# Half of every Toeplitz load on ScalarE's queue, and matmuls on zeros ahead of the first job

## The chip, the cores and the metric

The kernel runs on the 8 cores of one Trainium2 chip. Each core takes 24 of 192 channels and shares nothing with the others. The time is the device time of the slowest core, in microseconds. Cores 0 to 3 sit on one die and cores 4 to 7 on the other. Each core has five engines with their own instruction streams: TensorE (PE, its weight loads are PEld), VectorE (DVE), ScalarE (ACT), GpSimd (POOL) and SyncE (SP), which here only issues DMAs. DMAs are issued from SP's stream and from ACT's, each with a queue of its own, and are carried out by 16 DMA engines.

## The reference

The input is 32 images of 192 channels of 56 x 56 pixels. Twice the same step is done: a group norm (32 groups of 6 channels), a depthwise convolution with stride 1 and same padding, and the sum with the step's input. The first filter is 31 x 31 with a bias, the second is 11 x 11 and computed from a few parameters.

```python
x = x + conv(group_norm(x), weight_31x31, groups=192) + bias
x = x + conv(group_norm(x), kernels_11x11(coord, radius, weights), groups=192)
```

## The kernel before, in words

**Jobs.** A job is one channel in one convolution: F0 to F23 for the first, S0 to S23 for the second. `order_of_jobs` writes their order by hand: F0 to F8 alone, then S0, F9, S1, F10, ..., alternating, F22 and F23 one behind the other, and the last seconds alone. Every engine's program is a loop over this list; one turn of it is called a pass. Group g of six channels needs its own norm: the first norm of group 1 is computed in pass 3 (`NORM1_AT`), the second norm of group 0 in pass 6 (`NORM2_AT`), and so on. A root of the variance (`root`, L695) is ScalarE's part of a norm. The normalise of the job that uses a new norm first comes behind the root in the same pass (`JUST_NORMED`); for F6 that is pass 3.

**A job.** ScalarE normalises the channel into an image (L650), VectorE transposes it (L875), GpSimd or VectorE builds differences, ScalarE rounds the operand to its high part in two pieces (L666, L676), and VectorE computes the low parts (L889, L894). TensorE then multiplies by the Toeplitz matrix of the filter (108 matmuls for an F job, 27 for an S job, all at L1054). ScalarE copies one result (L687, L689, L691: `copy_middle`), VectorE adds and transposes back, and GpSimd adds the residual (L627). This runs two to three jobs ahead of TensorE. `statistics2` (L708 to L713) is ScalarE's part of the second norm's statistics.

**Toeplitz loads.** The filter's padded taps lie in DRAM (`padded1`, written by ScalarE's queue at the start). The matrix of a channel is a pattern of shifted rows of it, loaded by four DMAs, one for each band of 16 output rows, into a tile of 128 partitions (`load_toeplitz`, issues at L492). Band 3 has 8 rows. There are `T_RING = 2` tiles for the first convolution, so load k+2 can start only when F(k) is done (`conv_done`). SyncE issues all four bands in order 0, 2, 1, 3 at that moment (L525 is its wait), and also the loads of the second convolution, the input loads (`x`, in halves of a group), and the stores of the output. One semaphore per tile counts what has landed, and TensorE waits for all four bands ahead of a job. Both tiles are cleared before the first loads, tile 0 by GpSimd and tile 1 by ScalarE (L744).

**ScalarE's pass n**, in order: `copy_middle(n)`, normalise job n+3, the two high parts of job n+2, `statistics2` of job n-1 if that is an F job, roots of norms that are due, and the normalise that waited for one. For two F jobs in a row the high part of job n+2 waits for job n to be done.

Of the kernel before, what the change touches and what calls it, by code (L numbers as in the profile page):

```python
# [9 lines left out]
F32 = mybir.dt.float32  # L10
# [5 lines left out]
B, C_ALL, H, W = 32, 192, 56, 56  # L16
C = C_ALL // CORES
# [19 lines left out]
M = 2 * H  # L37
N = W // 2 * B
JH = W // 4
# [17 lines left out]
PLACES = [0, N_OP[FIRST], 2 * N_OP[FIRST]]  # L57
# [4 lines left out]
T_RING = 2  # L62
# [28 lines left out]
def is_first(n):  # L91
    return JOBS[n][0] == FIRST


def ordinal(n):

    return JOBS[n][1] * CG + JOBS[n][2]
# [28 lines left out]

BAND_ORDER = (0, 2, 1, 3)
LATE_BLOCKS = 2  # L130
N_EARLY = EARLY_SECONDS + T_RING

# [126 lines left out]
def conv_norm_kernel(nc, x, taps1, bias, coord, radius, weight2, out):  # L259
    f1, f2 = Filter(K1, -1), Filter(K2, 0)  # L260

    with ExitStack() as ctx:
# [3 lines left out]
        def sem(name):  # L266
            return ctx.enter_context(nc.semaphore(name))
# [4 lines left out]
        x_hi = sb("x_hi", [P, N_PLACES], F32R)  # L272
        x_lo = sb("x_lo", [P, N_PLACES], F32R)
# [37 lines left out]
        toep1_zeroed = [sem(f"toep1_zeroed{k}") for k in range(T_RING)]  # L311
        toep2_zeroed = sem("toep2_zeroed")
        idle_cleared = sem("idle_cleared")
        taps_chain = sem("taps_chain")
        radius_inverted = sem("radius_inverted")
        sums1_ready = sem("sums1_ready")
# [177 lines left out]
        def load_first(queue, k, bands):  # L494
            load_toeplitz(queue, k, f1, padded1, toep1[:, k % T_RING, :], toep1_landed[k % T_RING], bands)
# [8 lines left out]
        @block.sync  # L504
        def _(sp):
            def load_x(h):
                sp.dma_start(raw_half(h), dram_half(x, h)).then_inc(x_landed[h], 16)

            def store(h, c0=0, c1=CH):
                sp.dma_start(dram_half(out, h, c0, c1), raw_half(h, c0, c1)).then_inc(out_stored[h], 16)  # L510

            sp.dma_start(spare[:, AT_WORK1:AT_PADDED2], taps1).then_inc(taps1_landed, 16)
            for h in range(2):
                load_x(h)

            for k in range(T_RING):
                sp.wait_ge(padded1_begun, 16 * 5)
                sp.wait_ge(toep1_zeroed[k], 1 + k)
                load_first(sp, k, BAND_ORDER)
            sp.wait_ge(padded1_stored, 16 * 4)  # L520

            for n in range(len(JOBS)):
                if n > 0:

                    sp.wait_ge(conv_done, n)  # L525
                    k = ordinal(n - 1)
                    if is_first(n - 1):
                        if k + T_RING < C:
                            load_first(sp, k + T_RING, BAND_ORDER)
                        if k + T_RING == C:  # L530
                            for b in range(LATE_BLOCKS):
                                sp.wait_ge(idle_cleared, b + 1)
                                load_second(sp, N_EARLY + b, BAND_ORDER)
                    elif next_in_block(k) is not None:
                        load_second(sp, next_in_block(k), BAND_ORDER)
                if n == 4:
                    sp.wait_ge(w2_lo_ready, 2)
                    for e, size in enumerate((f2.plane, size2)):
                        sp.dma_start(padded2[:, e * f2.plane:e * f2.plane + size], padded2_tile[QUARTER * e:QUARTER * e + C, 0:size]
                                     ).then_inc(padded2_stored, 16)  # L540
                if n == 5:
                    sp.wait_ge(padded2_stored, 16 * 2)
                    sp.wait_ge(toep2_zeroed, 1)

                    load_second(sp, 0, BAND_ORDER)
                if n == AT[(SECOND, 0, 0)]:
                    load_second(sp, 1, BAND_ORDER)
                for h in LOADED_AT.get(n, []):
                    if h >= X_RING:
                        sp.wait_ge(out_stored[h - X_RING], 16)  # L550
                    load_x(h)
                for h in STORED_AT.get(n, []):
                    if h < X_HALVES - 1:
                        sp.wait_ge(residual_added, AT[(SECOND, h // 2, CH * (h % 2) + CH - 1)] + 1)
                        store(h)

            for h in range(X_HALVES):
                if AT[(SECOND, h // 2, CH * (h % 2) + CH - 1)] + 2 >= len(JOBS):
                    for c in range(CH):
                        sp.wait_ge(residual_added, AT[(SECOND, h // 2, CH * (h % 2) + c)] + 1)  # L560
                        store(h, c, c + 1)
            for h in range(X_HALVES):
                late = AT[(SECOND, h // 2, CH * (h % 2) + CH - 1)] + 2 >= len(JOBS)
                sp.wait_ge(out_stored[h], 16 * (CH if late else 1))

        @block.gpsimd
        def _(pool):
# [31 lines left out]
            nc.gpsimd.memset(rows1[:, :, K1 * f1.cell:], 0.0).then_inc(rows_zeroed, 1)  # L599
            nc.gpsimd.memset(toep1[:, 0, :].bitcast(F32), 0.0).then_inc(toep1_zeroed[0], 1)  # L600
            pool.wait_ge(toep1_zeroed[0], 1)
            nc.gpsimd.memset(padded2_tile, 0.0)
            nc.gpsimd.memset(spare[both, AT_WORK2:AT_SUMS2], 0.0).then_inc(area2_zeroed, 1)
            pool.wait_ge(area2_zeroed, 1)
# [34 lines left out]
        def _(act):  # L639
# [38 lines left out]
            def copy_middle(n):  # L678
                conv, g, c = JOBS[n]
                act.wait_ge(middle_done, n + 1)  # L680
                if n >= Y_RING:

                    act.wait_ge(residual_added, n - Y_RING + 1)
                bank = banks(n)[0]
                if conv == FIRST:
                    k = g * CG + c
                    nc.scalar.activation(p2_odd(n), acc[:, bank, 0:JQ * B].rearrange("p (k b) -> p k b", b=B), ACT.Identity,  # L687
                                         bias=bias_all[:, k:k + 1])
                    nc.scalar.activation(middles(n), acc[:, banks(n)[1], 0:JH * B], ACT.Copy).then_inc(middle_copied, 1)  # L689
                else:  # L690
                    nc.scalar.activation(p2(n), acc[:, bank, 0:JH * B], ACT.Copy).then_inc(middle_copied, 1)  # L691

            def root(f):
                act.wait_ge(var_ready, f + 1)
                nc.scalar.activation(small[:, 5:6], small[:, 4:5], ACT.Sqrt).then_inc(std_ready, 1)  # L695
# [45 lines left out]
            def clear_block1(part):  # L741
                size = f1.block // 2
                zeros = bass.AP(xt, AT_EVEN * B, [[N_T * B, P], [0, size]])
                nc.scalar.activation(toep1[:, 1, part * size:(part + 1) * size], zeros, ACT.Copy).then_inc(toep1_zeroed[1], 1)  # L744
# [6 lines left out]
            clear_block1(0)  # L751
            store_taps1(T_RING, C, padded1_stored)
            clear_block1(1)
            root(0)
            for n in range(AHEAD):
                normalise(n)
# [17 lines left out]
            def high_taps2():  # L774
# [2 lines left out]
                act.wait_ge(sums2_ready, 2)  # L777
                nc.scalar.activation(rows2_part(0).bitcast(F32R)[:, :, :, f2.D:f2.L], sums2, ACT.Copy).then_inc(w2_hi_ready, 1)

            for n in range(len(JOBS)):  # L780
                copy_middle(n)
                if n + AHEAD + 1 not in JUST_NORMED:
                    normalise(n + AHEAD + 1)
                high_inner(n + AHEAD)
                high_outer(n + AHEAD)
                if n > 0 and is_first(n - 1):
                    statistics2(n - 1)
                for norm in NORMS_AT[n]:
                    root(NORMS.index(norm))
                if n + AHEAD + 1 in JUST_NORMED:  # L790
                    normalise(n + AHEAD + 1)
                if n == 1:
                    lay_taps2()
                if n == 2:
                    high_taps2()
                if n == LAST_FIRST:

                    act.wait_ge(conv_done, FIRST_JOBS[-2] + 1)
                    for b in range(LATE_BLOCKS):
                        nothing = bass.AP(xt, AT_EVEN * B, [[N_T * B, P], [0, f2.block]])  # L800
                        nc.scalar.activation(toep1[:, 0, b * f2.block:(b + 1) * f2.block], nothing, ACT.Copy).then_inc(idle_cleared, 1)
# [227 lines left out]
        def _(pe):  # L1029
            pe.wait_ge(acc_zeroed, 1)  # L1030

            def matrix(n, k, part):

                f = f1 if is_first(n) else f2
                if is_first(n):
                    tile, block, at = toep1, f1.block, (ordinal(n) % T_RING) * f1.block
                else:
                    b = second_block(ordinal(n))
                    tile, block, at = (toep2, f2.block, b * f2.block) if b < T_RING else (toep1, f1.block, (b - T_RING) * f2.block)
                return bass.AP(tile, at + f.slot(k) * f1.slab + part, [[T_RING * block, P], [2, M]])  # L1040
# [116 lines left out]
```

## Time and profile before

| | us |
|---|---|
| median of 3 runs | 551.23 (550.16 to 552.3) |
| the profiled execution | 550.95 |
| its span on the slowest core (3) | 549.4 |
| span of core 5, the slowest of the other die | 548.0 |
| TensorE busy, core 3 | 437.8 (80%) |
| VectorE busy | 422.8 (77%) |
| GpSimd busy | 361.6 (66%) |
| ScalarE busy | 269.0 (49%) |

The profile is of one execution of the program on all cores. The span is the time from a core's first instruction to its last; the device time is a little longer. Busy times are sums over a core's instructions. The chain of waits follows back from the last instruction to what released it. All times in rows are microseconds from the start of the core's span.

### The profile page before, as it was taken

How to read it: one execution, taken by the hardware profiler on the slowest of the kernel's cores; microseconds unless marked ns; L12 is line 12 of the kernel's file. 1: busy time of each engine (PE TensorE's matmuls, PEld its weight loads, DVE VectorE, ACT ScalarE, POOL GpSimd, SP SyncE). 2: the span in 40 equal slices, each digit the busy share in tenths (PEclk: the TensorE clock that was granted, in tenths of full speed). 3: DMA queues.
4: the chain of work that ended last, by engine and by line, in shares of the span. 5: the costliest groups of instructions: out<-in, count | busy, mean ns of one | idle time of the engine just before them, and what ended most of it. 6: DMA issues, size and time to landing. Idle time of an engine off the chain costs nothing.

```text
span 549.4 us, 9436 instructions; the slowest of 8 cores (542.2 to 549.4 us)
## 1 busy us (share of the span) xinstructions
PE 437.8 (80%) x3240; PEld 416.9 (76%) x3240; DVE 422.8 (77%) x527; ACT 269.0 (49%) x405; POOL 361.6 (66%) x226
## 2 busy tenths in 40 slices
PE   0049588969579979969979998879969988976873
PEld 0049588969569969959969998769969988965763
DVE  5786857767765968888888899698798756778884
ACT  4444154447455635355446561653655545734430
POOL 7685674366627668297397779289379785536663
PEclk9999888979798979997999999889979997996998
DMA  7797999897997999996993999985995990351522
GB/s 205 210 200 179 232 167 181 153 200 141 202 183 128 187 215 161 163 237 194 167 186 75 240 222 194 175 205 101 148 151 103 244 152 1 72 164 27 154 102 100
DMA packets 127071, 89.56 MB, mean 163 GB/s; under 512 B 69152, under 2 KB 124576, under 8 KB 125008
## 3 DMA queue, kind: packets, MB, share of 16 engines
q1 hardware_dynamic: 126456, 87.67, 80.5%
q10 hardware_dynamic: 568, 1.29, 0.7%
q8 instruction: 26, 0.43, 0.4%
q14 instruction: 21, 0.17, 0.1%
HBM read 76.47 MB, written 12.47 MB: 162 GB/s over the span
## 4 chain that ended last, share of the span: by engine, by line
PE 29%; DVE 17%; issue 14%; POOL 13%; DMA 12%; SPq 8%; ACT 5%; POOLq 1%; DVEq 0%; ACTq 0%
PE acc L1054 29%; DMA toep<-padded 10%; SPq L492 8%; DVE x_lo L894 4%; POOL xt L620 4%; POOL xt L613 3%; DVE xt L875 3%; POOL xt L617 2%; DVE acc L909 2%; POOL raw L627 2%; ACT x_hi L676 2%; DVE x_lo L889 2%; POOL xt L618 2%; DMA padded<-raw 1%; DVE part L865 1%
## 5 line engine op out<-in xcount | busy, mean ns | idle before, releaser
L1054 PE MATMUL acc<-x_hi,toep 128*112 128x224 f32 (+3 forms) x2160 | 428.5, 300 | 104.1 <-DMA toep<-padded 65.0
L1054 PEld LDWEIGHTS acc<-x_hi,toep 128*112 128x112 f32 x2160 | 350.7, 195 | 120.9 <-issue 113.0
L1054 PE MATMUL acc<-x_lo,toep 128*112 128x224 f32 (+3 forms) x1080 | 324.2, 300 | 0.0
L1054 PEld LDWEIGHTS acc<-x_lo,toep 128*112 128x112 f32 x1080 | 210.8, 195 | 3.8
L627 POOL TENSOR_TENSOR raw<-yt,raw 128x896 f32<-128x896 f32 x48 | 132.9, 2769 | 35.6 <-DVE yt L920 35.6
L894 DVE TENSOR_TENSOR x_lo<-xt,x_hi 128x1536 fp32r<-128x1536 f32 (+1 forms) x48 | 102.3, 2131 | 19.0 <-ACT x_hi L676 18.9
L613 POOL TENSOR_TENSOR xt<-xt 128x960 f32<-128x960 f32 x22 | 49.7, 2258 | 101.4 <-DVE xt L875 101.4
L676 ACT ACTIVATE x_hi<-xt 128x1536 fp32r<-128x1536 f32 (+1 forms) x48 | 59.8, 1247 | 78.0 <-POOL xt L618 62.8
L620 POOL TENSOR_TENSOR xt<-xt 128x960 f32<-128x960 f32 x24 | 54.2, 2257 | 37.3 <-DVE xt L875 37.3
L650 ACT ACTIVATE images<-raw,norm 128x896 f32<-128x896 f32 x48 | 55.5, 1157 | 39.0 <-DVE xt L875 26.8
L909 DVE TENSOR_TENSOR acc<-acc,yt 128x896 f32<-128x896 f32 x48 | 52.1, 1085 | 27.6 <-PE acc L1054 25.3
L889 DVE TENSOR_TENSOR x_lo<-xt,x_hi 128x768 fp32r<-128x768 f32 (+1 forms) x48 | 56.3, 1172 | 19.2 <-ACT x_hi L666 19.2
L875 DVE STREAM_TRANSPOSE xt<-images 128x960 f32<-128x960 f32 x48 | 56.2, 1171 | 8.2 <-ACT images L650 5.9
L920 DVE STREAM_TRANSPOSE yt<-acc 128x896 f32<-128x896 f32 x48 | 53.0, 1105 | 3.7
L666 ACT ACTIVATE x_hi<-xt 128x768 fp32r<-128x768 f32 (+1 forms) x48 | 34.4, 717 | 40.2 <-PE acc L1054 20.7
L713 ACT ACTIVATE unread<-raw,part 96x896 bf16<-96x896 f32 (+1 forms) x48 | 41.1, 856 | 2.8
L617 POOL TENSOR_TENSOR xt<-xt 128x512 f32<-128x512 f32 x22 | 35.2, 1601 | 0.0
L618 POOL TENSOR_TENSOR xt<-xt 128x512 f32<-128x512 f32 x22 | 33.3, 1516 | 0.0
L708 ACT ACTIVATE unread<-raw 128x896 bf16<-128x896 f32 x24 | 22.6, 941 | 18.7 <-POOL raw L627 18.7
L901 DVE TENSOR_TENSOR yt<-acc,yt 128x448 f32<-128x448 f32 x24 | 14.8, 618 | 19.8 <-ACT yt L689 11.2
L615 POOL TENSOR_TENSOR xt<-xt 128x512 f32<-128x512 f32 x22 | 28.4, 1292 | 0.0
L865 DVE BATCH_NORM_STATS2 part<-raw 128x6 f32<-128x448 f32 (+1 forms) x48 | 26.5, 605 | 0.0
(70 smaller groups left out, 187.2 us busy)
## 6 DMA issues: line engine op xcount, KB each, us to landing
toep<-padded SPq DMA_DIRECT2D x24, 828.0 KB
toep<-padded SPq DMA_DIRECT2D x24, 702.0 KB
toep<-padded SPq DMA_DIRECT2D x24, 558.0 KB
raw<-x SPq DMA_DIRECT2D x8, 1344.0 KB, 11.8
out<-raw SPq DMA_DIRECT2D x7, 1344.0 KB, 5.7
toep<-padded SPq DMA_DIRECT2D x48, 117.0 KB
toep<-padded SPq DMA_DIRECT2D x24, 207.0 KB
toep<-padded SPq DMA_DIRECT2D x24, 94.5 KB
```

Source lines behind the costliest of these rows:

```text
L613: nc.gpsimd.tensor_tensor(outer_differences(), shifted_even(), repeated_odd(), ALU.subtract).then_inc(xd_ready, 1)
L617: nc.gpsimd.tensor_tensor(*inner_differences(1), ALU.subtract)
L620: nc.gpsimd.tensor_tensor(outer_differences(), repeated_odd(), shifted_even(), ALU.subtract).then_inc(xd_ready, 1)
L627: nc.gpsimd.tensor_tensor(rows, y_tile(n).rearrange("p (j h e) -> p h j e", h=HB, e=2), rows, ALU.add).then_inc(residual_added, 1)
L650: nc.scalar.activation(image[:, :, 1:1 + W], raw_rows(g, c), ACT.Identity, bias=norm[:, g % 2, 0:1], scale=norm[:, g % 2, 1:2]).then_inc(x ...
L676: nc.scalar.activation(high_part, source, ACT.Copy).then_inc(hi_outer_ready, 1)
L875: nc.vector.transpose(transposed(), image.rearrange("p h (j e) -> p j h e", e=2)[:, :, ::-1, :]).then_inc(xt_ready, 1)
L889: nc.vector.tensor_tensor(low_part, source, high_part.bitcast(F32), ALU.subtract).then_inc(lo_inner_ready, 1)
L894: nc.vector.tensor_tensor(low_part, source, high_part.bitcast(F32), ALU.subtract).then_inc(lo_outer_ready, 1)
L909: common = nc.vector.tensor_tensor(outer(n), outer(n), p2(n).unsqueeze(1).to_broadcast([P, 2, JH * B]), ALU.add)
L920: nc.vector.transpose(y_tile(n).rearrange("p (i s b) -> p s i b", s=2, b=B), outer(n).rearrange("p s (i b) -> p s i b", b=B)).then_inc(ima ...
L1054: last = nc.tensor.matmul(dst, matrix(n, w, part), src[:, cols].rearrange("p (j b) -> p j b", b=B), start=(m == matrices[0][0] and part == ...
```

## The change

It has two parts. First, bands 2 and 3 of each load of the 31x31 Toeplitz matrix are issued from ScalarE's stream, on its queue: those of load 0 behind its clear of the second tile, those of load k+2 at the head of the pass that follows F(k)'s, behind a wait for F(k) to be done. SyncE issues bands 0 and 1 (load 1 whole), and the loads of the second convolution as before. Second, TensorE runs 22 matmuls of 112 x 224 on zeros ahead of job 0, once the first transpose is done; GpSimd clears their operands. Their result is never read.

```diff
+WARM_UP = 22
+
 BAND_ORDER = (0, 2, 1, 3)
+LOW_BANDS, HIGH_BANDS = (0, 1), (2, 3)
...
-                load_first(sp, k, BAND_ORDER)
+                load_first(sp, k, BAND_ORDER if k else LOW_BANDS)
...
-                            load_first(sp, k + T_RING, BAND_ORDER)
+                            load_first(sp, k + T_RING, LOW_BANDS)
...
+            nc.gpsimd.memset(x_hi[:, PLACES[2]:PLACES[2] + JH // 2 * B].bitcast(F32), 0.0).then_inc(idle_place_zeroed, 1)
+            nc.gpsimd.memset(x_lo[:, PLACES[2]:PLACES[2] + M].bitcast(F32), 0.0).then_inc(idle_place_zeroed, 1)
...
             clear_block1(1)
+            act.wait_ge(padded1_begun, 16 * 5)
+            act.wait_ge(toep1_zeroed[0], 1)
+            load_first(act, 0, HIGH_BANDS)
             root(0)
...
+            def reload_high(n):
+
+                k = ordinal(n) + T_RING
+                if is_first(n) and k < C:
+                    act.wait_ge(conv_done, n + 1)
+                    if k == T_RING:
+                        act.wait_ge(padded1_stored, 16 * 4)
+                    load_first(act, k, HIGH_BANDS)
+
             for n in range(len(JOBS)):
+                if n > 0:
+                    reload_high(n - 1)
                 copy_middle(n)
...
+            pe.wait_ge(idle_place_zeroed, 2)
+            pe.wait_ge(xt_ready, 1)
+            for k in range(WARM_UP):
+                nc.tensor.matmul(acc[0:M, 7, 0:JH // 2 * B], x_lo[:, PLACES[2]:PLACES[2] + M], x_hi[:, PLACES[2]:PLACES[2] + JH // 2 * B],
+                                 start=True, stop=True)
```

## Rows read from the trace of the kernel before

**Rows 1.** The list of cores: span and mean granted clock.
```profile
core 3: 549.4 us, clock 0.926
core 5: 548.0 us, clock 0.802
```
**Rows 2.** TensorE's waits, core 3, then core 5: total, times, longest.
```profile
PE acc L1054 <- DMA toep<-padded: 65.0, 8, 35.6
PE acc L1054 <- DMA toep<-padded: 54.2, 6, 35.4
```
**Rows 3.** The chain, core 3, around load 5: start, duration, what.
```profile
98.14 0.58 SPq L492
...
114.19 25.31 PE acc L1054 x216
```
**Rows 4.** The chain, core 5, load 5 and the piece from F8 on.
```profile
99.12 0.58 SPq L492
...
115.19 26.86 PE acc L1054 x216
...
163.87 51.16 PE acc L1054 x376
```
**Rows 5.** Timeline of TensorE, core 3: start, duration, in brackets the idle time before.
```profile
114.19 0.50 PE L1054 MATMUL acc<-x_hi,toep 128*112 128x224 f32 x1 [4.82 <-DMA toep<-padded]
...
196.56 0.69 PE L1054 MATMUL acc<-x_hi,toep 128*112 128x448 f32 x1 [3.60 <-DMA toep<-padded]
```
**Rows 6.** DMA issues: count, KB each (bands 1, 2, 0, x, band 3).
```profile
toep<-padded SPq DMA_DIRECT2D x24, 828.0 KB
toep<-padded SPq DMA_DIRECT2D x24, 702.0 KB
toep<-padded SPq DMA_DIRECT2D x24, 558.0 KB
raw<-x SPq DMA_DIRECT2D x8, 1344.0 KB, 11.8
...
toep<-padded SPq DMA_DIRECT2D x24, 207.0 KB
```
**Rows 7.** Timeline of ScalarE, core 3.
```profile
15.65 3.56 ACT L744 ACTIVATE toep<-xt 128x4032 fp32r<-128x4032 f32 x1 [0.89 <-issue]
...
72.81 0.87 ACT L771 ACTIVATE raw<-raw 32x66 f32<-32x66 f32 x4
...
109.18 0.20 ACT L695 ACTIVATE small<-small 32x1 f32<-32x1 f32 x1 [5.45 <-DVE small L834]
111.51 1.15 ACT L650 ACTIVATE images<-raw,norm 128x896 f32<-128x896 f32 x1 [2.13 <-DVE norm L848]
...
267.69 0.20 ACT L695 ACTIVATE small<-small 32x1 f32<-32x1 f32 x1 [8.03 <-DVE small L834]
...
306.74 0.95 ACT L708 ACTIVATE unread<-raw 128x896 bf16<-128x896 f32 x1 [2.68 <-POOL raw L627]
```
**Rows 8.** Timeline of ScalarE, core 5.
```profile
112.46 1.15 ACT L650 ACTIVATE images<-raw,norm 128x896 f32<-128x896 f32 x1 [2.13 <-DVE norm L848]
...
154.16 1.16 ACT L650 ACTIVATE images<-raw,norm 128x896 f32<-128x896 f32 x1 [2.11 <-DVE norm L848]
```
**Rows 9.** Stretches, core 3: length, busy by engine, granted clock, DMA share, GB/s.
```profile
10.00:15.00 5.00, 0.00 (x0) 0.00 (x0) 4.52 (x4) 3.56 (x1) 1.40 (x23) 1.00 0.85 307
35.63:41.13 5.50, 5.50 (x29) 5.50 (x30) 4.67 (x7) 2.53 (x3) 4.28 (x5) 1.00 1.11 206
41.13:49.70 8.57, 8.57 (x83) 8.57 (x82) 3.37 (x3) 2.90 (x4) 5.56 (x4) 1.00 0.94 215
104.00:110.00 6.00, 5.37 (x52) 5.20 (x50) 5.15 (x12) 0.20 (x1) 0.99 (x1) 1.00 1.20 208
196.50:201.70 5.20, 5.14 (x14) 4.45 (x15) 2.81 (x2) 1.48 (x2) 4.78 (x2) 0.50 1.15 204
```
**Rows 10.** The stretch of F5 on core 5.
```profile
115.20:129.40 14.20, 14.20 (x110) 14.20 (x111) 9.02 (x9) 8.46 (x13) 11.13 (x7) 0.74 1.03 175
```
**Rows 11.** Timeline of VectorE, core 3: the first transpose.
```profile
27.13 1.18 DVE L875 STREAM_TRANSPOSE xt<-images 128x960 f32<-128x960 f32 x1 [1.35 <-ACT images L650]
```

More of the change, by code:

```diff
@@ L313, in conv_norm_kernel @@
         idle_cleared = sem("idle_cleared")
+        idle_place_zeroed = sem("idle_place_zeroed")
         taps_chain = sem("taps_chain")
```

## The prediction

> **What bounds the kernel now.** First the list of cores [rows 1]: the time is that of the slowest core, and two stand within 1.4 us of each other, core 3 (549.4 us, clock 0.926) and core 5 (548.0 us, clock 0.802), one on each die. Both have to be followed. Then the waits of TensorE [rows 2]: the largest on either core is for a Toeplitz load, 65.0 us in 8 waits and 54.2 us in 6, more than half of it ahead of job 0. The rest falls in the first 200 us, where nearly every job is a 31x31 one (F0 to F9 below, with S0 and S1 of the second convolution among the last) and needs a whole load. The chain shows the pattern [rows 3, 4]: F3 ends, SyncE begins to issue load 5 (98.14 on core 3, 99.12 on core 5), and F5 starts at 114.19 and 115.19: 16.05 and 16.07 us. In between TensorE has done F4 and then stood idle, 4.82 us on core 3 [rows 5]. From 163.87 core 5 runs 51.16 us without a hole [rows 4]: F8, S0, F9, S1, F10. What delays F8 there delays all that follows. After some 215 us VectorE, GpSimd and ScalarE set the pace.
>
> **The change, part by part.** With F(k) done, bands 0 and 1 of load k+2 (558 + 828 = 1386 KB) still go out on SyncE's queue at once; bands 2 and 3 (702 + 207 = 909 KB) [rows 6] only when ScalarE reaches the head of its next pass. The wait added there, for F(k)'s end, costs nothing by itself: the copy queued behind it waits for a later event of TensorE. What counts is when ScalarE gets there, and what issuing takes.
>
> *Issuing.* 0.58 us for one [rows 3], 1.2 us for two, 22 times. In an ordinary pair of passes ScalarE has a hole of 2.68 us ahead of 306.74 [rows 7], which hides it; without that cover it would be 1.2 us a pair. Behind the root at 267.69 [rows 7] and its like in the next group the issue is followed without a hole by a copy, a normalise and two high parts that VectorE soon takes. Both paid whole are 2.4 us, both hidden 0; I take 1.0.
>
> *Load 5, the term that decides.* ScalarE's pass 3 ends with the square root of the norm of the second group and the normalise of F6; only then comes pass 4 with bands 2 and 3 of load 5. The root comes at 109.18, after 5.45 us of waiting for VectorE, and the normalise ends at 111.51 + 1.15 = 112.66 [rows 7], 14.5 us behind F3's end; on core 5 at 112.46 + 1.15 = 113.61 [rows 8], 14.5 us as well. Then the transfer: in 104 to 110 us the rate is 208 GB/s [rows 9], so 909 KB take 4.4 us and a whole load of 2295 KB 11.0 of its 16.05 us, which leaves some 5 us of issuing, latency and gaps, 4.4 to 5 with a shorter load. Alone that is 14.5 + 4.4 + 4.4 = 23.3 us, 7.3 later than now. But F4 ended at 114.19 - 4.82 = 109.37, so bands 0 and 1 of load 6 (6.7 us) and the first small load of the other queue are under way. Shared evenly, they cost the 4.4 us of bands 2 and 3 once more: 11.7 later. No row has two streams of Toeplitz packets side by side, so I take the middle of the ends: 9.5 us later.
>
> The Trainium skill (DMA: Bandwidth & Descriptors, Queues, rings and completion order) has each DMA engine go round-robin between the queues that it has work for. By that rule the upper end would hold, and the total would be 2.2 us higher.
>
> *The other early loads.* Load 3: the head of pass 2 comes at 72.81 + 0.87 = 73.7 [rows 7], and 73.7 + 8.8 = 82.5; F3 now starts at about 85, since x and load 2 keep the DMA engines busy: 0, ends -2.5 and +2. Loads 2, 4 and 6: their bands 2 and 3 go out a few us late, but the job ahead of each (F1 aside, which has x behind it) has longer to run: 0. Load 7 is issued some 6 us late, behind high parts and statistics, and 6 + 8.8 = 14.8 is still inside 16; but the x load (1344 KB [rows 6], 6.5 us at 208 GB/s), so far behind it in one queue, now stands beside its bands 2 and 3: 0, up to +5.
>
> *F8.* On core 5 it starts at 163.87, 34.5 us behind F5's end (129.4, [rows 4, 10]), kept back by load 8. The head of pass 7, again behind a root and a normalise, is at 154.16 + 1.16 = 155.3 [rows 8], 25.9 us behind F5's end; with 8.8 that is 34.7: +0.2. But F7, itself held no longer than before and started later, now ends close to it, and then F8 does not start at the low clock: F5, started low, took 14.2 us at mean clock 0.74 [rows 10]; both jobs of the piece from 115.19 took 26.86 [rows 4], so the second 12.7. That gives 1.5 back. Together -1.3, ends -3 and +5.
>
> *S1.* On core 3 it waits 3.60 us for its own small load [rows 5], which stands behind all of load 10, and then runs 5.2 us at granted clock 0.50 [rows 9]. Now two bands less stand ahead of it: up to 3.6 + 2.6 = 6.2 us back. On core 5 that hole is not there [rows 4]: 0.
>
> *Job 0.* The 22 matmuls wait for the first transpose, which ends at 28.31 [rows 11]. At the slow pace (29 in 5.50 us from 35.63 on, against 83 in the next 8.57; the clock column reads 1.00 in both, the pace does not [rows 9]) they take 4.2 us and end at 32.5, before load 0 is there: they cost nothing. If the full clock were kept, the 29 would take 29 x 8.57/83 = 3.0 us [rows 9], 2.5 us less. But TensorE then idles 3.1 us again, and the nearest row, the idle time of 3.60 us ahead of S1 [rows 5], was followed by clock 0.50 [rows 9]. I take 0, ends -2.5 and 0. Bands 2 and 3 of load 0 go out at 15.65 + 3.56 = 19.2 [rows 7], behind ScalarE's clear, while SyncE goes on to load 1: some of load 1 may slip ahead, or the two queues fill the engines sooner: 0, ends -1.5 and +1.5. GpSimd's two memsets lie ahead of small tap arithmetic that no early job needs: 0.
>
> **Sum.** Core 5: 548.0 + 9.5 - 1.3 + 1.0 = 557.2. Core 3: 549.4 + 9.5 - 1.3 - 6.2 + 1.0 = 552.4. So core 5 becomes the slowest. Around the span lie 550.95 - 549.4 = 1.55 us, which gives 558.75 for the profiled execution; the median of the runs shown, 551.23, is 0.3 above its 550.95. Predicted: **559.0 us**.
>
> **Rivals.**
> *Absorbed.* Load 5's late bands move alone (+7.3), load 3 lands early (-2.5), F8 takes its lower end (-3) and the issues are hidden: 548.0 + 1.8 + 1.55 = 551.4, no change. For it speaks the idle share of all engines; against it, that the chain on core 5 has no hole behind F8.
> *Two queues move small packets faster.* In 10 to 15 us, with both queues at work, the rate was 307 GB/s [rows 9], against 208 with one queue of Toeplitz packets. F2, F3, F7 and F8 wait for loads. At 250 GB/s a load takes 9.2 instead of 11.0 us: 4 x -1.8, and load 5's late bands cost 7.3 - 0.8 = 6.5: 548.0 - 7.2 + 6.5 - 1.3 + 1.55 = 547.6, faster. It decides from about 230 GB/s on. Against it: what moved in that stretch were few large transfers. The Trainium skill (DMA: Bandwidth & Descriptors, Rules for kernel authors) says that spreading DMAs over issuing engines does not raise bandwidth and saves only issue time. By that rule this rival falls.
> *x ahead.* The x load runs wholly in front of load 7's late bands, and sharing gives load 5 its upper end: 548.0 + 11.7 + 5 + 1.0 + 1.55 = 567.3. An even split between the queues speaks against so much.
>
> **How the numbers follow.** A measurement of this kernel can tell about 0.5% (2.8 us) from no change, 548.4 to 554.0. The forecast has 0.60, some 0.03 of it below 554.0; absorbed 0.18; faster queues 0.15; x ahead 0.07. That is slower 0.64, same 0.21, faster 0.15. The likeliest case's own range, from its ends for load 5 and job 0, is 554 to 563; reaching to the others until 2 in 10 are out gives 549 to 567.
>
> **What would show it.** Right: bands 2 and 3 of load 5 are issued behind the normalise of F6; F5 starts 23 to 28 us behind F3's end; core 5 is the slowest; S1 waits no longer on core 3; F0 begins at the slow pace. Wrong: F5 starts within 20 us of F3's end; the rate is clearly above 208 GB/s where both queues carry Toeplitz packets; or ScalarE's high parts after 215 us come late enough to hold VectorE by over 1 us a pair.

## The result and the profile after

| | before | after |
|---|---|---|
| median of 4 runs, us | 551.24 (550.16 to 552.3) | 568.12 (566.73 to 568.92) |
| ratio, 95% interval | | 1.0304 (1.0274 to 1.0333) |
| the profiled execution, us | 550.95 | 567.62 |
| its span on the slowest core, us | 549.4 (core 3) | 566.1 (core 7) |

The change costs 3.0%, 9 us more than the 559.0 forecast and just above the range. The list of cores after (span, mean granted clock), which answers to [rows 1]:

```profile
core 3: 563.3 us, clock 0.927
core 5: 561.6 us, clock 0.923
core 7: 566.1 us, clock 0.930
```

Core 5 ran at clock 0.80 in the profile before and at 0.92 here, and so did the rest of its die (cores 4 to 7). Core 3 is at 0.93 in both, so the terms are best compared on core 3.

TensorE's waits for a Toeplitz load after, core 3, then core 5 (total, times, longest), against [rows 2]:

```profile
PE acc L1080 <- DMA toep<-padded: 52.2, 7, 13.4
PE acc L1080 <- DMA toep<-padded: 53.2, 7, 13.4
```

This looks like less than the 65.0 and 54.2 before, and is more. Before, 35.6 us of core 3's total was the wait ahead of F0. Now most of that stands under the 22 matmuls' own wait for VectorE, and 5.1 us is left here. Without F0's share the loads cost 29.4 us before and 47.1 now: 17.7 more.

The chain of waits on core 5 around loads 5 and 7 (start, duration, what), against [rows 4] and [rows 8]:

```profile
109.82 0.21 ACT small L701
112.15 0.04 ACT images L656
112.22 0.61 ACTq L496
112.86 11.46 DMA toep<-padded
124.45 14.10 PE acc L1080 x108
142.72 0.62 ACTq L496
143.37 19.73 DMA toep<-padded
```

This is the forecast path for load 5: root, normalise, and only then ScalarE issues bands 2 and 3 (ACTq). F3 ended at 96.5. So the issue came 15.7 us behind it (14.5 were forecast) and F5 began 27.9 us behind it (23 to 28 were forecast). Core 5 is the extreme: over the eight cores F5 begins 23.7 to 27.9 us behind F3's end, median 25.1, against 15.6 to 16.1 before. The next step was not forecast: load 7's late bands, issued at 142.72, take 19.73 us.

The first matmul of F2, F5, F7 and F16 on core 7 after, with the idle time ahead of it in brackets:

```profile
75.46 0.50 PE L1080 MATMUL acc<-x_hi,toep 128*112 128x224 f32 x1 [12.71 <-DMA toep<-padded]
...
127.53 0.50 PE L1080 MATMUL acc<-x_hi,toep 128*112 128x224 f32 x1 [9.88 <-DMA toep<-padded]
...
162.52 0.50 PE L1080 MATMUL acc<-x_hi,toep 128*112 128x224 f32 x1 [10.25 <-DMA toep<-padded]
...
339.74 0.50 PE L1080 MATMUL acc<-x_hi,toep 128*112 128x224 f32 x1 [8.06 <-DMA toep<-padded]
```

The same for F2, F5 and F7 in the kernel before:

```profile
64.72 0.50 PE L1054 MATMUL acc<-x_hi,toep 128*112 128x224 f32 x1 [4.47 <-DMA toep<-padded]
...
109.42 0.36 PE L1054 MATMUL acc<-x_hi,toep 128*112 128x224 f32 x1 [1.23 <-DMA toep<-padded]
...
139.10 0.50 PE L1054 MATMUL acc<-x_hi,toep 128*112 128x224 f32 x1 [2.52 <-DMA toep<-padded]
```

F2 and F7 wait 8 us longer each, F5 9, and F16, which had not waited at all, 8. Core 7's clock was 0.81 before and 0.93 after, so part of this is that jobs became shorter. On core 3, with equal clocks, F2 waits 6.41 and then 13.36, F5 4.82 and 9.55, F7 6.15 and 11.62, F16 nothing and 4.91, and F10 nothing and 3.95. F2, F7, F10 and F16 have something in common: an x load or a store (1344 KB each, [rows 6]) stands on SyncE's queue while their late bands stand on ScalarE's.

The load of F16 in the chain of core 7:

```profile
312.50 0.61 ACTq L496
...
313.13 26.47 DMA toep<-padded
...
339.74 5.33 PE acc L1080 x33
```

909 KB took 26.5 us. On SyncE's queue stood a store, the loads of an S job and an x load:

```profile
314.53 0.35 SPq L514 DMA_DIRECT2D out<-raw  x1
314.97 3.53 SPq L496 DMA_DIRECT2D toep<-padded  x4
324.51 0.34 SPq L511 DMA_DIRECT2D raw<-x  x1
```

The packets that each queue moved (q1 is SyncE's, q10 ScalarE's) show why. This is core 7, 152 to 153 us, an x load on q1 and load 7's band 2 on q10 (packets, MB, share of the DMA engines):

```profile
DMA packets 73, 0.42 MB, mean 420 GB/s; under 512 B 0, under 2 KB 36, under 8 KB 36
...
q1 hardware_dynamic: 37, 0.40, 104.9%
q10 hardware_dynamic: 36, 0.02, 7.6%
```

The same view of 56 to 64 us, Toeplitz bands on both queues:

```profile
DMA packets 2516, 1.56 MB, mean 195 GB/s; under 512 B 646, under 2 KB 2515, under 8 KB 2515
...
q10 hardware_dynamic: 1210, 0.73, 40.9%
q1 hardware_dynamic: 1305, 0.82, 40.1%
```

A packet here is what the profile counts as one. With small packets on both queues each gets about half. Beside x each queue again sends the same number of packets, 37 and 36, but one of x's carries 10.8 KB (0.40 MB in 37) and one of band 2 some 0.6 KB (0.73 MB in 1210 of this kind). ScalarE's queue then moves 0.02 MB in a microsecond, a twentieth of what SyncE's moves. A microsecond later x is through, and the same load has the engines almost to itself:

```profile
q10 hardware_dynamic: 298, 0.19, 71.9%
q1 hardware_dynamic: 17, 0.02, 13.3%
```

The queues share by turns of packets and not by bytes. The Trainium skill (DMA: Bandwidth & Descriptors, Queues, rings and completion order) says that a DMA engine drains a whole packet, typically some 9 to 17 descriptors, from one queue before it switches to the next. The trace agrees that turns go by count, 37 against 36; whether one turn is one of the profile's packets or several, these counts do not show.

### The profile page after: what moved, and what is told of

Its sections match the earlier page's. It is cut to its first block, busy times and chain, and to the rows that moved or that the text cites. A ratio compares the mean times of both kernels' runs of the same rounds, so it can differ in the third digit from the quotient of the medians.

```text
span 566.1 us, 9509 instructions; the slowest of 8 cores (552.8 to 566.1 us)
## 1 busy us (share of the span) xinstructions
PE 432.3 (76%) x3262; PEld 411.0 (73%) x3262; DVE 422.2 (75%) x527; ACT 267.6 (47%) x405; POOL 361.2 (64%) x228
## 4 chain that ended last, share of the span: by engine, by line
POOL 19%; issue 18%; DMA 18%; DVE 16%; PE 15%; ACT 9%; ACTq 3%; POOLq 1%; DVEq 0%
DMA toep<-padded 17%; PE acc L1080 15%; POOL xt L626 5%; POOL xt L619 4%; DVE xt L895 4%; POOL raw L633 3%; POOL xt L623 3%; POOL xt L624 3%; DVE x_lo L914 3%; ACT x_hi L682 3%; ACTq L496 2%; DVE acc L929 2%; DVE x_lo L909 1%; ACT unread L714 1%; ACT x_hi L672 1%
## 5 line engine op out<-in xcount | busy, mean ns | idle before, releaser
L1080 PE MATMUL acc<-x_hi,toep 128*112 128x224 f32 (+3 forms) x2160 | 419.7, 295 | 97.9 <-DMA toep<-padded 51.8
L1080 PEld LDWEIGHTS acc<-x_hi,toep 128*112 128x112 f32 x2160 | 343.0, 191 | 115.4 <-issue 108.1
L1080 PE MATMUL acc<-x_lo,toep 128*112 128x224 f32 (+3 forms) x1080 | 319.1, 295 | 0.0
L1080 PEld LDWEIGHTS acc<-x_lo,toep 128*112 128x112 f32 x1080 | 206.4, 191 | 3.6
L626 POOL TENSOR_TENSOR xt<-xt 128x960 f32<-128x960 f32 x24 | 54.2, 2257 | 37.2 <-DVE xt L895 37.0
```

Of the source, the lines that this page charges most:

```text
L626: nc.gpsimd.tensor_tensor(outer_differences(), repeated_odd(), shifted_even(), ALU.subtract).then_inc(xd_ready, 1)
L1080: last = nc.tensor.matmul(dst, matrix(n, w, part), src[:, cols].rearrange("p (j b) -> p j b", b=B), start=(m == matrices[0][0] and part == ...
```

## The experiments

Two theories stood against each other. *Lateness*: the late bands cost because ScalarE issues them behind other work of its pass. *Company*: they cost because the x load on the other queue takes nearly all bytes while they are under way. Each can be had without the other. The expectations call the first the theory of the place and the second that of sharing. Times are medians in us; the kernel before stood at 551.15, 551.56 and 552.11 in the three sets.

### The two parts of the change

The first kernel has the bands without the warm-up, the second the warm-up without the bands.

```diff
-            for k in range(WARM_UP):
-                nc.tensor.matmul(acc[0:M, 7, 0:JH // 2 * B], ...
```


> The change without its matmuls on zeros and without their two memsets: bands 2 and 3 go out on ScalarE's queue as in the change. If the 17 us lie in the loads (where they go out, and what moves beside them), this is as slow as the whole change, 567 to 569 us. If the matmuls ahead of job 0 or their clock cost anything, it comes out 1 us or more below 567.

568.33, ratio 1.0294 (1.0246 to 1.0343): the whole cost is here.

> The matmuls on zeros alone, all loads on SyncE's queue as before. Theory: they end some 3 us before load 0 lands, F0 still begins at the slow pace (14.0 us for F0), and the time is that of before, 550.7 to 551.8 us. Rival: the clock is kept and F0 takes 11.3 us: 548.5 us.

551.9, ratio 1.0004 (0.9981 to 1.0028). TensorE on core 7 of the changed kernel, warm-up and first matmul of F0:

```profile
28.38 4.42 PE L1055 MATMUL acc<-x_hi,x_lo 128*112 128x224 f32 x22 [28.38 <-DVE xt L895]
37.39 0.50 PE L1080 MATMUL acc<-x_hi,toep 128*112 128x224 f32 x1 [4.59 <-DMA toep<-padded]
```

The stretch from there (length, busy by engine, granted clock, DMA share, GB/s):

```profile
37.39:43.00 5.61, 5.61 (x30) 5.61 (x31) 4.88 (x6) 3.39 (x3) 2.77 (x3) 0.50 1.04 189
```

TensorE idles 4.59 us behind the warm-up, and F0 begins at 0.50, the 1.2 GHz level, as [rows 9] had its pace. A longer warm-up, without the bands, closes the hole:

```diff
-WARM_UP = 22
+WARM_UP = 60
```


> All loads on SyncE's queue as before; 60 matmuls on zeros instead of 22. They begin at 28.3 us, and at the slow pace for the first ones and the full pace for the rest they last till 36 to 38, about when load 0 lands (35.5). If the clock is kept, F0 takes 11.3 instead of 14 us at the cost of up to 2 us of later start: total 549 to 551. If zeros do not raise the clock, all 60 take 11 us, F0 starts at 39.7 or later and the total is 555.

551.74, ratio 0.9999 (0.9976 to 1.0023). F0's stretch on core 7:

```profile
37.50:48.80 11.30, 11.30 (x110) 11.30 (x109) 6.62 (x8) 5.30 (x6) 7.39 (x6) 1.00 1.00 211
```

Now F0 runs at the full clock and takes 11.3 us, not some 14. But the 60 matmuls end 0.9 us after load 0 has landed (36.6), and that landing was itself later than in the profile before. As a median over cores F0 ends at 48.4, against 48.3. A warm-up sized to end as the load lands was not tried.

### Which loads

Late bands on ScalarE's queue for loads 0 to 10 only, then for 11 to 23 only, both without warm-up.

```diff
-                            load_first(sp, k + T_RING, LOW_BANDS)
+                            load_first(sp, k + T_RING, LOW_BANDS if k + T_RING <= 10 else BAND_ORDER)
...
-                if is_first(n) and k < C:
+                if is_first(n) and k <= 10:
```


> Bands 2 and 3 of loads 0 to 10 on ScalarE's queue, those of loads 11 to 23 on SyncE's as before; no matmuls on zeros. On core 3 the end of F10 moved by 13.8 us from before to the change (215.8 to 229.6) and the end of the last job by 13.9. If all is lost in the early loads, this takes 564 to 567 us, nearly all of the change's loss. If the late loads take a half (by load 16, for which F16 waited 8.1 us on core 7), it takes 559 to 562.

563.88, ratio 1.0234 (1.0187 to 1.0281).

> Bands 2 and 3 of loads 11 to 23 on ScalarE's queue, those of loads 0 to 10 on SyncE's as before; no matmuls on zeros. By the theory that the issues hide in ScalarE's idle time and load 16 is the one place where a job waits: 552 to 557 us, with F16 waiting for its load. If the issues themselves hold ScalarE's work back (1.4 us in each of 13 passes), 560 or more without such a wait.

554.43, ratio 1.0061 (1.0035 to 1.0088). Most of the cost is in the loads up to 10, those of the first 215 us, but the late loads, which the forecast gave nothing beyond the issuing, have a share. F16 on core 5 of this kernel:

```profile
326.76 0.50 PE L1067 MATMUL acc<-x_hi,toep 128*112 128x224 f32 x1 [5.17 <-DMA toep<-padded]
```

Three of eight cores wait 5 to 7 us there and the slowest core is one of them. F23's wait, which ends with a copy by ScalarE, grew too: from 4.0 to 4.3 us on cores 0 to 3 before to 5.3 to 5.8 us on all cores.

### Lateness and company apart

*prompt*: in passes 0 to 6 ScalarE issues the late bands where it has just waited for F(n) anyway, ahead of high part, statistics, root and normalise.

```diff
-                if n > 0:
+                if n > 0 and n - 1 not in PROMPT:
                     reload_high(n - 1)
...
                 high_inner(n + AHEAD)
+                if n in PROMPT:
+                    reload_high(n)
```


> As the change without matmuls on zeros, but in passes 0 to 6 ScalarE issues bands 2 and 3 of load k+2 right behind the first high part of job k+2, which waits for F(k)'s end anyway, instead of at the head of the next pass, where they stood behind statistics, a root and a normalise. Theory of the place: F5 then starts 17 to 19 us behind F3's end instead of 26 to 27, and with F3, F7 and F8 also earlier the total falls to 556 to 560 us. Theory of sharing (an urgent load loses to whatever moves on the other queue, x and the next load's bands 0 and 1): only the loads that stand beside nothing gain, F2 still waits some 12 us, and the total stays at 561 or more.

559.81, ratio 1.012 (1.0062 to 1.0178).

*x_after*: the late bands as in the change, but SyncE issues an x load only once the newest Toeplitz load has landed.

```diff
+                    last = max(k for k in range(C) if AT[(FIRST, k // CG, k % CG)] <= n or k < T_RING or FIRST_JOBS[k - T_RING] < n)
+                    sp.wait_ge(toep1_landed[last % T_RING], 16 * BANDS * (last // T_RING + 1))
                     load_x(h)
```


> As the change without matmuls on zeros, but SyncE issues each x load only when the newest Toeplitz load has landed, so x never moves beside bands 2 and 3. Theory of sharing: F2 starts some 5 to 8 us earlier, F7 and F10 gain a few us each, total 558 to 563. Theory of the place: F5 is still 26 us behind F3's end, x costs little, total 565 to 568.

568.36, ratio 1.0306 (1.0281 to 1.033): nothing gained, where company was expected to give 5 to 10 us back.

*prompt_x_after* has both edits.

> Both edits together: prompt issue in passes 0 to 6, and x behind the Toeplitz load that has landed. If place and x are the two causes and independent, the gains add, to 551 to 555 us. If a third cause remains (two Toeplitz streams side by side moving less than one, or bands 0 and 1 of the next load in front), 556 or more.

554.64, ratio 1.0051 (1.0031 to 1.007).

*one_queue_late*: all bands on SyncE's queue, but bands 2 and 3 only when ScalarE has reached the head of its pass.

```diff
                             load_first(sp, k + T_RING, LOW_BANDS)
+                            sp.wait_ge(head_reached, k + 1)
+                            load_first(sp, k + T_RING, HIGH_BANDS)
...
-                    load_first(act, k, HIGH_BANDS)
+                    nc.scalar.activation(head_mark[:], inverse_count[0:1], ACT.Copy).then_inc(head_reached, 1)
```


> One queue and the late moment: SyncE issues all four bands, but bands 2 and 3 of load k+2 only when ScalarE has reached the head of its pass (a small copy there tells it), and what stands behind them in SyncE's stream waits too. Load 0 as before, no matmuls on zeros. Theory of the place: F5 starts 23 to 25 us behind F3's end, as nothing else moves then, total 560 to 566. Theory that the second queue is what costs: under 557.

559.99, ratio 1.0149 (1.0129 to 1.017).

F2 and F5 in these kernels: x_after, core 5:

```profile
66.09 0.50 PE L1072 MATMUL acc<-x_hi,toep 128*112 128x224 f32 x1 [4.42 <-DMA toep<-padded]
...
128.28 0.50 PE L1072 MATMUL acc<-x_hi,toep 128*112 128x224 f32 x1 [16.23 <-DMA toep<-padded]
```

prompt, core 5, F2 (F5 has no wait there):

```profile
74.91 0.50 PE L1073 MATMUL acc<-x_hi,toep 128*112 128x224 f32 x1 [11.55 <-DMA toep<-padded]
```

one_queue_late, core 7:

```profile
67.34 0.50 PE L1071 MATMUL acc<-x_hi,toep 128*112 128x224 f32 x1 [5.96 <-DMA toep<-padded]
...
122.34 0.50 PE L1071 MATMUL acc<-x_hi,toep 128*112 128x224 f32 x1 [12.50 <-DMA toep<-padded]
```

The two causes show in different jobs. F2's wait goes when x stands back (4.42) or when there is one queue (5.96), and stays when the bands are prompt (11.55): that is company. F5's wait for its load goes when the bands are prompt, and stays in the other two: that is lateness. (On six of the eight cores of prompt a wait of 2.2 to 5.7 us for ScalarE's copy stands in its place, and F5 begins 17.8 to 19.4 us behind F3's end.) F7 and F10 go with F2. F7's median wait over the cores is 4.1 us before and 9.4 in the change; it stays in prompt (8.5) and goes in x_after (4.6) and one_queue_late (5.8). F10 waits for its load on every core of the change (0.6 to 5.8 us) and on six of prompt (2.0 to 6.1), and on none of x_after and one_queue_late, though its bands are just as late there. From F3's end to F5's start it is 27.5 us in x_after (100.77 to 128.28), and 24.1 in one_queue_late (98.22 to 122.34); over all cores 27.1 to 27.6 and 22.4 to 24.4. The forecast had 27.7 for sharing and 23.3 for late bands alone.

| us | one queue | late bands on ScalarE's queue |
|---|---|---|
| issued at once (prompt: the first 7 jobs) | 551.6 | 559.8 |
| issued late | 560.0 | 568.3 |

Lateness costs 8.4 and 8.5, the second queue 8.2 and 8.3: here they add up. That they agree to a tenth is luck, as the interval of prompt alone is 3 us wide to either side. Nor is the second queue's part all x's: the left column has load 0 on one queue, the right one has it split, and the next runs put a price of its own on that. That x_after alone gained nothing says where company can be bought back: with late bands the x load is moved behind a load that lands late, and so into the next one (on core 5 it goes out at 66.02, and load 3's low bands only behind it). F3 then waits 6.3 us as a median over the cores, where it had not waited, and load 5's 27.5 us run from there. With prompt bands the same edit is worth 5.2 us, again with the 3 us of prompt's interval.

### Back towards one queue

To prompt_x_after, load 0 whole on SyncE's queue is added, and then loads 11 to 23 too.

```diff
-                load_first(sp, k, BAND_ORDER if k else LOW_BANDS)
+                load_first(sp, k, BAND_ORDER)
...
-            load_first(act, 0, HIGH_BANDS)
```


> As prompt issue with x behind the landed load (554.6 us), but load 0 whole on SyncE's queue as before. There F0 started 1.4 to 3 us later than with one queue (37.9 as the median of the cores against 34.9 and 36.1). If that is load 1 slipping ahead of load 0's bands 2 and 3, F0 starts at 35 to 36 again and the total is 552 to 553.5 us. If load 0 is not on the path, it stays at 554.6.

552.05, ratio 0.9992 (0.9973 to 1.0012), from 1.0051: load 0's split cost about 0.6%, some 3 us. As a median over cores F0 starts at 35.6 instead of 38.0: load 1, whole on SyncE's queue, takes its turns between load 0's late bands.

> Load 0 and loads 11 to 23 whole on SyncE's queue, bands 2 and 3 of loads 2 to 10 on ScalarE's, issued promptly, x behind the landed load. If the place and the company of the transfers are all that the second queue costs, this is the time of before, 550 to 552.5 us. If two queues as such moved Toeplitz packets slower or faster, the loads ahead of F2, F3, F5 and F7 would show it, and the total would be 3 us or more away.

550.14, ratio 0.996 (0.9942 to 0.9978). Two queues for loads 2 to 10, issued promptly and kept away from x, end 0.4% below the kernel before. That is less than the 0.5% that the prediction took as what can be told from no change, though the interval excludes no change, so it is a hint of a gain and not a shown one. Which of its edits gives it was not separated. Its waits for Toeplitz loads on core 3 are 56.0 us in 7 against 65.0 in 8 [rows 2]:

```profile
PE acc L1072 <- DMA toep<-padded: 56.0, 7, 33.8
```

The last run asks whether late_loads' 3 us are x's company: its kernel with x_after's edit.

> Bands 2 and 3 of loads 11 to 23 on ScalarE's queue at the head of its pass (554.4 us), and now x behind the landed load. Theory that the 3 us there are F16's wait for load 16, held up by x and a store on the other queue: F16 waits under 1 us, total 550.5 to 552.5. Theory that they are the issues on ScalarE: total stays at 554 or more with F16 not waiting.

555.87, ratio 1.0068 (1.0044 to 1.0092): no gain. F16 no longer waits, but F17 does on two cores by over 3 us, as on core 5:

```profile
340.97 0.33 PE L1069 MATMUL acc<-x_hi,toep 128*112 128x224 f32 x1 [3.80 <-DMA toep<-padded]
```

The x load moved out of F16's load and into F17's: on core 5 SyncE issues it at 319.62 and load 17's low bands only behind it, from 320.06 on, 4.8 us behind F15's end. F3 and F8, whose loads are all on one queue here, waited 3 and 2.5 us longer than before. So F16's wait is company; how much of the 3 us it is, and how much is issuing on ScalarE and F23, stays open.

## Why the prediction missed

The sign held, and of the mechanism lateness did; the company of x on the other queue was missed or put at nothing, and the size with it. Step by step on core 3, whose clock was the same in both profiles (starts and ends of jobs from TensorE's timeline, as in [rows 5]):

| step, core 3 | forecast | measured |
|---|---|---|
| F1's end (load 0's split) | 0 | +2.5 |
| F3's end (F2's longer wait, F3's gone) | 0 | +1.1 |
| load 5: F3's end to F5's start, 16.1 to 26.2 | +9.5 | +10.1 |
| load 7: F5's start to F7's, 31.4 to 36.5 | 0 | +5.1 |
| F8: no wait, full clock | -1.3 | -5.4 |
| S1: no wait, full clock | -6.2 | -6.2 |
| F10: a wait of 3.95 and a slow start | 0 | +6.7 |
| issuing | +1.0 | not seen by itself |
| all | +3.0 | +13.9 |

**Load 5** was right in place and mechanism. On core 5 it cost 11.8 us (27.9 against 16.07), the upper end, which was the price of sharing; on core 3 10.1, and between the medians over the cores 9.2 (25.1 against 15.9). The middle that I took, 9.5, lies between them.

**Loads 7, 10 and 2** are the step that failed. "The other early loads: 0" passed over that x, which used to stand behind load 2 in one queue, now stands beside its late bands; for load 7 I saw it and put "0, up to +5", and it cost 5.1 on core 3. Load 10 has no term at all, only the time that S1 gets back from it, and cost 6.7 there. Load 2 cost 1.1, as F3's wait went in return for F2's. The reason given, "an even split between the queues speaks against so much", read an even split as one of bytes. It is one of packets, as 37 against 36 shows. [rows 6] had the sizes of the transfers; what was not looked at was the packet sizes. The section of the Trainium skill that the prediction cites says that the turn is a packet's. With the packet sizes the rival *x ahead* (567.3, given 0.07) would have been nearer to hand: that x goes wholly in front of the late bands is nearly what the runs show. That it came within 0.8 us of 568.12 is luck: its sum has no term for load 0, F2, F10 and F16.

**F8** gave more back than forecast for the reason stated: F7 began so late that load 8 was there.

**S1** gave back the 6.2 us forecast on core 3, and F10 took them with a wait for load 10. Its late bands are issued behind ScalarE's statistics, 6.1 us behind F8's end, and the x load goes out at the same moment on SyncE's queue. On core 3:

```profile
195.75 3.08 ACTq L496 DMA_DIRECT2D toep<-padded  x2
196.05 0.58 SPq L511 DMA_DIRECT2D raw<-x  x1
...
215.55 0.50 PE L1080 MATMUL acc<-x_hi,toep 128*112 128x224 f32 x1 [3.95 <-DMA toep<-padded]
```

And the packets of core 7 from 199 to 200 us, x on q1 and load 10's late bands on q10:

```profile
q1 hardware_dynamic: 34, 0.37, 101.3%
q10 hardware_dynamic: 34, 0.02, 7.2%
```

It is company that makes this wait: it is gone on every core of x_after and one_queue_late, where the same bands go out as late. The forecast asked what is late next for F8 and did not ask it for S1.

**Job 0.** The warm-up was worth nothing and F0 began slowly, as forecast, because TensorE idled again. The split of load 0 cost some 3 us (2.5 at F1's end on core 3) where 0 was taken and +1.5 was the upper end.

**The slowest core** became 7, not 5. Before, it was 6.6 us below core 3; it had F10's end 16.6 us later, and F16's wait of 8 us made that 24.6, of which 23.3 are left at the end. Its clocks differ between the profiles (0.81 and 0.93), so these differences are not clean. On core 3 more was given back later (F16 ends 19.6 later, the span is 13.9 longer); why not on core 7 was not looked into.

**Faster queues** (547.6) is refuted by the time, and the rate was no higher: 195 GB/s in 56 to 64 us, where both queues carried Toeplitz packets, against 206 and 208 from one [rows 9]. **Absorbed** fell with load 5.

## What to carry to other kernels

Before a transfer is split over a second queue, list what stands on the first queue beside it, with the packet size of each: small packets share with large ones by turns, so the small transfer hardly moves until the large one is done. Ask it of every load in the list, not only of the one on the critical path. A DMA that an engine issues from its in-order stream is as late as everything in front of it in that stream; put the issue where the engine has just waited for the releasing event, ahead of any root or normalise. A wait that goes is only a gain when the next transfer in line is already there.

## What the runs showed of the hardware

- Two queues take turns by packets. Beside x, a Toeplitz stream ran at 36 packets a microsecond, and at 298 in the next, with x gone. Beside a store, an x load and SyncE's own Toeplitz bands 909 KB took 26.5 us.
- A DMA issue on ScalarE can be slow and holds what stands behind it. At 145.16 on core 7 the two issues took 5.49 us instead of 1.35, and the copy behind them began 3.89 us late:

```profile
145.16 5.49 ACTq L496 DMA_DIRECT2D toep<-padded  x2
...
150.81 0.45 ACT L693 ACTIVATE yt<-acc,bias_all 128x224 f32<-128x224 f32 x1 [3.89 <-issue]
```

  SyncE had issued load 7's low bands and the x load just before, from 141.05 and 142.39 on:

```profile
141.05 1.30 SPq L496 DMA_DIRECT2D toep<-padded  x2
142.39 1.42 SPq L511 DMA_DIRECT2D raw<-x  x1
```

  On [rows 3] SyncE's own issue took 0.58 us. What sets the length of a blocked issue was not measured.
- TensorE's clock fell to 0.50 after 4.59 us of idling behind 22 matmuls, and stayed at 1.00 where 60 ran right up to F0.
